# Row maxima of a causal attention in five parts that cross the heads' borders; PSUM banks and copies regrouped

### What does this kernel compute?

```python
Q, K, V = jnp.split(jnp.einsum('bsi,oi->bso', x, W_qkv), 3, axis=-1)   # to heads; rope on Q and K
scores = jnp.einsum('bhqd,bhkd->bhqk', Q, K) / jnp.sqrt(jnp.float32(d_k))
scores = jnp.where(causal, scores, -jnp.inf)
attn = jax.nn.softmax(scores, axis=-1)
out = jnp.einsum('bhqk,bhkd->bhqd', attn, V)
...
# second attention: the same with S = 4096, other weights and no rope
# then feed-forward stages, a linear attention and an attention over heads
```

### Which lines change?

The first pass of a head no longer has to end with the second pass before it. Its jobs are ordered in five parts of query tiles (0 to 15, then 28 to 31, 24 to 27, 20 to 23 and 16 to 19), in the order in which the second pass comes to them; each part has its own reduction, turn, split, store and semaphore. Jobs are spread evenly by their columns over all 36 rounds and begin 23.5 rounds ahead of the head's own second pass, so that about 65% of a head's first pass lie beside the second pass of the head before and 35% beside its own. The ring of `first_ps` runs on across heads. `second_ps` has four banks instead of three; `acc_ps` has one instead of two, in which the four column groups are copied out one by one after rounds 3, 7, 11 and 15 and together after round 35. The copies stand behind the third exponential of the following round.

```diff
+MAX_PARTS = [range(0, 16), range(28, 32), range(24, 28), range(20, 24), range(16, 20)]
+PART_FROM = [0, 4, 8, 12, 16]
+LAG = 2
...
+    jobs, due = [], []
+    for n, part in enumerate(MAX_PARTS):
+        for qt in part:
+            keys = (qt + 1) * P
+            for piece, k0 in enumerate(range(0, keys, BANK)):
+                width = min(BANK, keys - k0)
+                last = k0 + width == keys
+                jobs.append((qt, k0, width, qt * P - k0 if last else None, piece))
+                due = [(wait - 1, of) for wait, of in due]
+                if due and due[0][0] == 0:
+                    jobs.append(("turn", due.pop(0)[1]))
+        due.append((LAG, n))
+    return jobs + [("turn", n) for _, n in due]
...
-    work = [sum(job[2] for job in jobs[:j + 1]) for j in range(len(jobs))]
-    job_end = [sum(w <= work[-1] * min(1.0, (g + 1) / R / 0.88) for w in work) for g in range(R)]
-    FS, NS, NE = 3, 3, 8
+    LEAD = 23.5
+    columns = [0 if job[0] == "turn" else job[2] for job in jobs]
+    begun = [sum(columns[:j]) / sum(columns) * R - LEAD for j in range(J)]
+    ahead = sum(t < 0 for t in begun)
+    ready = sum(j < ahead for j in turns)
+    FS, NS, NE = 3, 4, 8
+
+    FIRST_END = [4 * p + 3 for p in range(4)]
+    READS = 5
...
-        acc_ps = ps("acc_ps", [P, 2, BANK])
+        acc_ps = ps("acc_ps", [P, BANK])
...
                 if loads:
                     sp.wait_ge(pv_done, h.at(T, NE))
                     load(h.next(2))
+                for n in range(ready, len(MAX_PARTS)):
+                    store_shift(h, n)
                 store_out(h, 0)
                 if not last:
-                    store_shift(h.next(1))
+                    for n in range(ready):
+                        store_shift(h.next(1), n)
                 store_out(h, 1)
...
+                slot = (h.r * J + j) % FS
+                pe.wait_ge(first_read, h.at(J, j + 1))
+                if jobs[j][0] == "turn":
+                    n = jobs[j][1]
+                    part = MAX_PARTS[n]
+                    pe.wait_ge(max_ready, h.at(len(MAX_PARTS), n + 1))
+                    pe.transpose(first_ps[0:len(part), slot, 0:P], neg_max[:, part.start:part.stop],
+                                 ident_f[:, :]).then_inc(first_ready, 1)
+                    return
...
             def times_v(h, g):
 
+                if g == 0:
+                    pe.wait_ge(acc_read, h.at(READS, 1))
+                elif g - 1 in FIRST_END:
+                    pe.wait_ge(acc_read, h.at(READS, 2 + FIRST_END.index(g - 1)))
...
-                n, j = h.next(1), len(jobs) + 1 if last else 0
-                if not last:
-                    pe.wait_ge(loaded[n.slot], n.filled(LOADED))
+                n, j = h.next(1), ahead
                 for g in range(R):
-                    if j == len(jobs):
-                        turn_maxima(n)
-                        j += 1
+                    m, t0 = (h, 4 * g + 4) if g + 1 < R else (n, 0)
+                    if g + 1 in PART_FROM:
+                        shift_there(h, PART_FROM.index(g + 1))
                     if g + 1 == R and not last:
-                        pe.wait_ge(shift_stored, n.past(2 * DMA, 2 * DMA))
-                    m, t0 = (h, 4 * g + 4) if g + 1 < R else (n, 0)
+                        shift_there(n, 0)
+
+                    def jobs_due(j, place):
+                        while begun[j % J] + R * (j >= J) <= g + place / 5 and not (last and j >= J):
+                            if j == J:
+                                pe.wait_ge(loaded[n.slot], n.filled(LOADED))
+                            first_job(n if j >= J else h, j % J)
+                            j += 1
+                        return j
+
                     for i in range(4):
-                        j = job_if_due(n, j, j < job_end[g])
+                        j = jobs_due(j, i if i < 2 else i + 1)
                         if i == 2:
                             times_v(h, g)
-                            j = job_if_due(n, j, j < job_end[g])
+                            j = jobs_due(j, 3)
                         if g + 1 < R or not last:
                             scores(m, t0 + i)
-                    while j < job_end[g]:
-                        j = job_if_due(n, j, True)
+                while j < J + ahead and not last:
+                    first_job(n, j - J)
+                    j += 1
...
             first = Head(0, 0)
             pe.wait_ge(loaded[0], LOADED)
-            for j in range(len(jobs)):
+            for j in range(ahead):
                 first_job(first, j)
...
             def copy_out(h, g):
-                s = COPIES.index(g)
-                act.wait_ge(out_stored[s], h.past(4 * DMA, 0))
-                act.wait_ge(pv_done, h.at(T, NE + 4 * g + 4))
-                nc.scalar.copy(out_t[:, s, :], acc_ps[:, s, :]).then_inc(acc_read, 1)
+                if g in FIRST_END:
+                    p = FIRST_END.index(g)
+                    act.wait_ge(out_stored[0], h.past(4 * DMA, 0))
+                    act.wait_ge(pv_done, h.at(T, NE + 4 * g + p + 1))
+                    nc.scalar.copy(out_t[32 * p:32 * p + VW, 0, :], acc_ps[32 * p:32 * p + VW, :]).then_inc(acc_read, 1)
+                elif g == R - 1:
+                    act.wait_ge(out_stored[1], h.past(4 * DMA, 0))
+                    act.wait_ge(pv_done, h.at(T, NE + 4 * g + 4))
+                    nc.scalar.copy(out_t[:, 1, :], acc_ps[:, :]).then_inc(acc_read, 1)
...
-                for j, (qt, _, width, _, piece) in enumerate(jobs):
+                for j, job in enumerate(jobs):
+                    slot = (h.r * J + j) % FS
                     dve.wait_ge(first_ready, h.at(J, j + 1))
-                    nc.vector.reduce_max(piece_max[:, qt, piece:piece + 1], first_ps[:, j % FS, 0:width],
+                    if job[0] == "turn":
+                        n = job[1]
+                        rows = len(MAX_PARTS[n])
+                        turned = first_ps[0:rows, slot, 0:P]
+                        dve.wait_ge(shift_stored[n], h.past(2 * DMA, 0))
+                        nc.vector.tensor_copy(shift_hi[0:rows, n, :], turned).then_inc(hi_ready, 1)
+                        dve.wait_ge(hi_ready, h.at(len(MAX_PARTS), n + 1))
+                        nc.vector.tensor_tensor(shift_lo[0:rows, n, :], turned, shift_hi[0:rows, n, :],
+                                                ALU.subtract).then_inc(first_read, 1)
+                        continue
+                    qt, _, width, _, piece = job
+                    nc.vector.reduce_max(piece_max[:, qt, piece:piece + 1], first_ps[:, slot, 0:width],
                                          AX.X).then_inc(first_read, 1)
...
+                    if j in ends:
+                        part = MAX_PARTS[ends.index(j)]
+                        dve.wait_ge(first_read, h.at(J, FS + j + 1))
+                        nc.vector.tensor_reduce(neg_max[:, part.start:part.stop], piece_max[:, part.start:part.stop, :],
+                                                AX.X, ALU.max, negate=True).then_inc(max_ready, 1)
```

More of the change, by code:

```diff
@@ L131, in attention @@
     rounds = second_pass_rounds()
-    J = len(jobs) + 1
+    J = len(jobs)
+    turns = [j for j, job in enumerate(jobs) if job[0] == "turn"]
+    ends = [max(j for j, job in enumerate(jobs) if job[0] in part) for part in MAX_PARTS]
     R, T = len(rounds), 4 * len(rounds)
-    work = [sum(job[2] for job in jobs[:j + 1]) for j in range(len(jobs))]
-    job_end = [sum(w <= work[-1] * min(1.0, (g + 1) / R / 0.88) for w in work) for g in range(R)]
-    FS, NS, NE = 3, 3, 8
-    COPIES = (max(i for i, tiles in enumerate(rounds) if any(t[1] < 4 for t in tiles)), R - 1)
+    LEAD = 23.5
[6 more added lines that the diff above has]
+    READS = 5
     LOADED = 7 * DMA
@@ L156, in attention @@
         neg_max = sb("neg_max", [P, TILES], F32)
-        shift_hi = sb("shift_hi", [TILES, P], BF16)
-        shift_lo = sb("shift_lo", [TILES, P], BF16)
+        shift_hi = sb("shift_hi", [16, len(MAX_PARTS), P], BF16)
+        shift_lo = sb("shift_lo", [16, len(MAX_PARTS), P], BF16)
         first_ps = ps("first_ps", [P, FS, BANK])
         second_ps = ps("second_ps", [P, NS, BANK])
-        acc_ps = ps("acc_ps", [P, 2, BANK])
+        acc_ps = ps("acc_ps", [P, BANK])
         loaded = [sem(f"{tag}_loaded{i}") for i in range(3)]
@@ L168, in attention @@
         hi_ready = sem(f"{tag}_hi_ready")
-        shift_stored = sem(f"{tag}_shift_stored")
+        shift_stored = [sem(f"{tag}_shift_stored{n}") for n in range(len(MAX_PARTS))]
         second_ready = sem(f"{tag}_second_ready")
@@ L188, in load, with store_shift @@
                 sp.dma_start(v_cols[:, h.slot], v_cols_dram[n]).then_inc(full, DMA)
[L190 to L194, removed]
+            def store_shift(h, n):
+                part = MAX_PARTS[n]
+                sp.wait_ge(first_read, h.at(J, FS + turns[n] + 1))
+                for row, half in ((ROWS, shift_hi), (ROWS + 1, shift_lo)):
```

(76 more changed lines are left out.)

### What does the profiler show before the change?

One profiled execution on the slowest core, in us unless ns is written; L12 is line 12 of the kernel. 1 busy time (PEld: TensorE's weight loads), 2 busy tenths in 40 slices (PEclk: granted clock), 3 DMA queues, 4 the chain that ended last, 5 costly groups with the idle time before them and its releaser, 6 DMA issues. The chain is left out here.

```text
span 6337.9 us, 169186 instructions
## 1 busy us (share of the span) xinstructions
PE 5662.7 (89%) x63492; PEld 3385.3 (53%) x63492; DVE 4182.0 (66%) x6934; ACT 2696.5 (43%) x5424; POOL 1260.9 (20%) x681
## 2 busy tenths in 40 slices
PE   7599999999995986999999999969888989688789
PEld 3245555555553652555555555446554555466655
DVE  5688898888853236888898888332345622899822
ACT  1047776777771221676776777702221111000011
POOL 1497900000000111000000000001221000677700
PEclk9789999999997996899999999979999999777799
DMA  5412201001003133101001010031101110100010
GB/s 175 139 50 79 76 29 33 25 27 33 19 6 121 33 102 102 31 19 33 29 22 33 19 33 19 5 113 37 37 13 58 37 48 27 35 20 20 10 45 27
DMA packets 216611, 288.34 MB, mean 45 GB/s; under 512 B 17186, under 2 KB 188196, under 8 KB 207140
## 3 DMA queue, kind: packets, MB, share of 16 engines
q1 hardware_dynamic: 198180, 246.14, 12.5%
q0 software_dynamic: 4064, 25.18, 1.2%
q10 hardware_dynamic: 13600, 6.56, 0.4%
HBM read 183.19 MB, written 94.11 MB: 44 GB/s over the span
## 5 line engine op out<-in xcount | busy, mean ns | idle before, releaser
L357 DVE TENSOR_REDUCE a_piece_max<-a_first_ps 128x1 f32<-128x512 f32 (+3 forms) x4608 | 2643.4, 639 | 490.1 <-PE a_first_ps L240 457.4
L329 ACT ACTIVATE a_exps<-a_second_ps 128x512 f32<-128x512 f32 (+3 forms) x4608 | 2242.3, 566 | 1109.5 <-PE a_second_ps L240 1105.8
L240 PE MATMUL a_first_ps<-a_k_rows,a_q_rows 96*32 96x512 bf16 (+3 forms) x18432 | 2063.2, 379 | 140.4 <-DMA a_v_cols<-v_cols 99.0
L240 PE MATMUL a_second_ps<-a_q_rows,a_k_rows 98*32 98x512 bf16 (+3 forms) x18432 | 1893.9, 365 | 36.1 <-ACT a_exps L329 26.4
L276 PE MATMUL a_acc_ps<-a_exps,a_v_cols 128*32 128x512 f32 (+3 forms) x9216 | 1244.9, 561 | 1.5 <-issue 1.0
L240 PEld LDWEIGHTS a_first_ps<-a_k_rows,a_q_rows 96*32 96x32 bf16 x18432 | 683.0, 96 | 783.3 <-DVE a_piece_max L357 401.2
L240 PEld LDWEIGHTS a_second_ps<-a_q_rows,a_k_rows 98*32 98x32 bf16 x18432 | 735.0, 97 | 597.6 <-ACT a_exps L329 272.7
L894 POOL MEMSET m_spread<- 16x256 f32 x2 | 0.6, 302 | 2814.4 <-POOLq L1966 2814.4
L1040 PE MATMUL f_up_ps<-f_xt,f_wi 128*128 128x512 f32 x896 | 408.5, 599 | 6.6 <-DMA f_bias_out<-in_L_ffn_down_bias_dram 6.6
L276 PEld LDWEIGHTS a_acc_ps<-a_exps,a_v_cols 128*32 128x32 f32 x9216 | 357.5, 110 | 97.4 <-ACT a_exps L329 4.5
L1051 PE MATMUL f_y_ps<-f_wd,f_act_t 128*128 128x256 f32 x1792 | 392.1, 379 | 0.0
(11 more groups left out here) (216 smaller groups left out, 5471.8 us busy)
## 6 DMA issues: line engine op xcount, KB each, us to landing
v_cols<-p_v_tiles SPq DMA_DIRECT2D x16, 1024.0 KB, 6.9
a_v_cols<-v_cols SPq DMA_DIRECT2D x32, 512.0 KB
f_raw<-x SPq DMA_DIRECT2D x32, 512.0 KB, 4.6
q_parts<-p_parts SPq DMA_DIRECT2D x32, 384.0 KB, 2.7
k_parts<-p_parts SPq DMA_DIRECT2D x32, 384.0 KB, 2.7
a_q_rows<-q_parts SPq DMA_DIRECT2D x32, 384.0 KB
a_k_rows<-k_parts SPq DMA_DIRECT2D x32, 384.0 KB
x<-f_y SPq DMA_DIRECT2D x24, 512.0 KB, 3.2
```

The source lines that it names most:

```text
L240: done = pe.matmul(out[c:c + 32], left[:, c:c + 32], right, start=start, stop=stop, tile_position=(0, c))
L329: nc.scalar.activation(exps[:, t % NE, start:BANK], second_ps[:, t % NS, start:BANK], ACT.Exp, scale=HD ** -0.5).then_inc(exp_ready, 1)
L357: nc.vector.reduce_max(piece_max[:, qt, piece:piece + 1], first_ps[:, j % FS, 0:width], AX.X).then_inc(first_read, 1)
```

### How long did it take before?

| what | value |
|---|---|
| time, median of 3 (lowest to highest) | 6338.74 us (6333.15 to 6342.98) |
| the profiled execution | 6339.66 us, its span 6337.9 us |
| TensorE (PE) busy | 5662.7 us, 89% |
| VectorE (DVE) busy | 4182.0 us, 66% |
| ScalarE (ACT) busy | 2696.5 us, 43% |
| mean granted clock | 0.925 of full speed |

### What was expected?

The prediction took TensorE's queue, coupled to VectorE through three banks, to set the end. Savings of 28 + 55 + 4 = 87 us per attention, 175 us in both, gave 6163 us, 8 times in 10 between 6085 and 6275 us.

### Faster or slower?

Change in run time: +6.3%.

| | median of the runs | ratio to before, 95% interval |
|---|---|---|
| before | 6337.72 us | |
| with the change | 6734.04 us (6730.23 to 6744.62) | 1.0628 [1.0609, 1.0646] |

A forecast was written before the change was run, and what follows sets the result against it.

The forecast's parts named there:

- the forecast's sum: Both attentions: 28 + 55 + 4 = 87 us saved per attention, 175 us in both.
- strongest rival: Heads: part 2's stores behind the next head's load, TensorE waits 6 us, copies 2 us; 6360 us; slower 0.08.
- the forecast's 94 us: Each of fifteen heads per attention: predicted length with the change, from 97.7 us before.
- gain of 3.7 us per head: Fifteen heads: spread jobs take border gap and part of waits, fourth bank some ScalarE wait; 55 us per attention.
- mean of 97.7 us: Fifteen heads of the attention before the change: 1465.5 us together, taken as heads of one length.
- lone first pass: Start of each attention, 81 us of maxima alone: falls to the 65% of columns going ahead, saves about 28 us.
- last head: End of each attention: takes on 35% of a first pass, paced by ScalarE, with fourth bank 4 us shorter.

### Why was the prediction wrong?

The prediction was 6163 us, faster by 175 us; measured were 6734 us, slower by 396 us.

**The main cause is the order of transfers in one DMA queue.** The maxima of query tiles 24 to 27 (part 2, counting the five parts from 0) are now stored, as two transfers of 1 KB, early in a head's own second pass, and SyncE issues them right behind the load of the head after next, about 2 MB. They came through only when the load was done: issued at 1162 to 1163.6 us, TensorE released at 1185.4 us, after 13.3 us of standing still. In the first attention there are 14 such waits, 163.9 us together; in both there are 27, 312.0 us. With the load alone moved behind these stores the kernel took 6358.8 us, so 375 of the 396 us are the order of the load. With the load left in place and the stores in ScalarE's queue the wait at that part was gone while the load still ran (6433.8 us); with the store made earlier than the load, by a first pass 27 rounds ahead instead of 23.5, the 13 us waits were gone as well (6475.0 us, raised by other costs).

On the Trainium skill's page "DMA: Bandwidth & Descriptors", the section "Queues, rings and completion order" says that each DMA engine takes descriptors of one ring in order and goes round between the rows of different issuers; that agrees with 22 us from issue to release behind the load in SyncE's queue and no wait at that part from ScalarE's. The same page's section "Issuing engines are not separate DMA queues" says that starting DMAs from several engines saves only the time on the sequencer; here it took a 13.3 us wait away, so the measurement decides against reading it that far.

**The step that failed: the forecast's sum put this wait at nothing.** The prediction named it only as its strongest rival, and mis-sized it there: a load of 25 us, a part wanted 19 us into the head, so a wait of 6 us, with 2 us more for the copies from the single bank, 100.5 us a head and 6360 us in all. (By its own pieces, the forecast's 94 us with 6 and 2 on top, that rival is 102 us a head, which gives an estimated 6400 us.) Measured were 13.3 us of wait. The 25 us of traffic were set against the head's start, while the load is first issued 2.5 us after it, at 1155.8 us, and the rows behind it were in nearly 30 us after that; TensorE asked at 1172.1 us, 19 us after the head's start at 1153.3 us, as forecast, so the gap was 13 us where 6 were allowed. The trace before could have shown most of that: there too the load is first issued 2.5 us into a head, and its traffic ends some 29 us into it. And a long wait costs more than itself: the granted clock fell to 0.50 during it and rose again only at about 1189.4 us, so that a head of 113.1 us stands against 97.6 us for one without a load, 15.5 us for a wait of 13.3; the other 2.2 us are TensorE's longer busy time, 98.06 us against 95.89. The copies and banks cost 0.8 us a head instead of 2. The rival was given 8% though its pieces, a load of 25 us ahead in the queue and a part wanted after 19 us, were both in hand.

**The gain of 3.7 us per head failed too.** The prediction took waits of the weight-load queue, 9.3 us for VectorE and 7.1 us for ScalarE in a head, as time in which TensorE could have worked, and the 6.3 us for which VectorE stands idle at the border of two heads as time to be won. But over one head before the change, 1652.57 to 1748.25 us, the row of busy times (PE first) reads:

```profile
1652.57:1748.25 95.68, 95.27 (x1705) 55.25 (x1701) 83.67 (x148) 70.77 (x147) 0.00 (x0) 1.00 0.09 28
```

TensorE was busy 95.27 of 95.68 us at full clock: by this row the loads waited while matmuls ran, and VectorE's 6.3 us at the border were no idle time of TensorE either. The profile models the ends of matmuls, so the row alone is no proof, but the runs agree. In a head without a load the weight loads waited 10.4 us for ScalarE with the banks as before the change and 2.6 us with the new ones, and the head with the longer waits was the shorter one, 96.8 against 97.6 us. The row of busy times for a head without a long wait, with the load behind the stores:

```profile
1754.80:1852.40 97.60, 95.89 (x1709) 62.29 (x1705) 86.82 (x160) 73.82 (x151) 0.00 (x0) 1.00 0.02 6
```

The first pass now fills the border, and VectorE's work grew by 3.2 us (83.67 to 86.82 us), as the prediction estimated; but TensorE does no less and stands idle 1.7 instead of 0.4 us, 1.0 us of it in one wait of a transpose of the maxima for VectorE. A head became 1.9 us longer instead of 3.7 us shorter. With the old banks it was 96.8 us, so the new banks with their five copies cost 0.8 us of that, the parts and the spread 1.1 us. The mean of 97.7 us that the prediction started from also hid that two heads in three take 95.7 us and every third, where the loop over three heads goes round, 101 to 103 us; spreading work over rounds did not shorten those either.

**The lone first pass was sized nearly right.** Forecast were 28 us less per attention, as only 65% of the columns go ahead. From the first reduction to the first product of the second pass it took 53.3 us instead of 85.8 us, 32.5 us less: the reductions alone 53.9 instead of 79.5 us, and the 6 us between the last of them and the second pass are gone too. That the last copy of head 0 starts 28.3 us earlier (446.5 instead of 474.8 us), so near the forecast, is luck: the attention began 3.8 us earlier, and head 0's second pass took 8 us longer, 4.3 us of them in a wait for shift rows. With the load behind the stores it starts 35.6 us earlier.

**The last head went the other way.** Forecast were 4 us less, as ScalarE was to set its pace; it takes 88.6 us instead of 82.6. It now does a third of a first pass beside its second, and TensorE, busy 74.45 us in it before, is busy 86.44 us: it leaves 2 us idle. With the old banks the last head took 87.4 us, so the new ones did not help.

The sum per attention, forecast and measured (first attention, by the starts of the last copies; the last column is the change with the load moved behind the stores of parts 2 to 4):

| term | forecast | with the change | load behind the stores |
|---|---|---|---|
| to the end of head 0 | -28 us | -28.3 us | -35.6 us |
| heads 1 to 14 | -55 us (15 heads) | +230.1 us | +44.1 us |
| last head | -4 us | +6.0 us | +6.0 us |
| sum | -87 us | +207.8 us | +14.5 us |

The 44.1 us of heads 1 to 14 in the last column are 3.2 us a head, more than the 1.9 us of a head without a turn of the loop: heads with the turn take up to 107 us there instead of 103, and the head ahead of a turn 99.5 to 101.5 us. The traces show where the time stands: with the load behind the stores TensorE waits for issue twice at each of the four turns, 22.3 us together, and before the change once, 3.6 to 3.8 us each time; and VectorE waits for issue in the head ahead of each turn, 12.9 us in 4 waits, where before it had none. Why the code of the change is slower at its turns stays open.

### What carries over to other kernels?

When a small transfer that someone waits for is made more often or earlier, look at what stands ahead of it in its own DMA queue, and count from the issue of that to its last byte: here moving one bulk load behind three tiny stores was worth 375 us. Before promising gain from spreading work, read the busy time of the engine that sets the end over one undisturbed period: by 95.27 of 95.68 us there were 0.4 us of idle time to win here, whatever the waits of the queues feeding it add up to, and no run with the parts had shorter heads. With the load behind the stores and the banks as before, the five parts took 6331.0 us, the same as the kernel before within about 0.1%: what the shorter lone pass saves, the heads give back. A wait that gets longer can also hide another one (here the loop's turn), so taking it away can give back less than was counted for it.

### What did the hardware show unexpectedly?

- A transfer of 1 KB took 22 us from issue to release behind a load whose tail used only one to two tenths of the DMA engines; in another queue the same store was in time while that tail ran.
- TensorE came to a stand at 1172.1 us. Its granted clock was 1.00 between 1172 and 1174 us, 0.50 from 1176 us on, and back at 1.00 between 1190 and 1192 us, though work had begun again at 1185.4 us.
- The turn of a loop over three heads cost a head 6 to 8 us (101 to 103 against 95.7 us before; 105.7 against 97.6 us with the load behind the stores), with waits for issue of 2 to 4 us; in one such head the clock was at 0.50 between 1253 and 1257 us, just after them.
